# Causal masks in 32-column pieces, a split P x V and a shorter lead in a fused attention and feed-forward layer

**Profile.** One profiled execution on the slowest core, in us unless ns is written; L12 is line 12 of the kernel. 1 busy time (PEld: TensorE's weight loads), 2 busy tenths in 40 slices (PEclk: granted clock), 3 DMA queues, 4 the chain that ended last, 5 costly groups with the idle time before them and its releaser, 6 DMA issues. The chain is left out here.

```text
span 463.0 us, 12120 instructions
## 1 busy us (share of the span) xinstructions
PE 410.4 (89%) x4088; PEld 321.4 (69%) x4149; DVE 358.2 (77%) x888; ACT 298.3 (64%) x535; POOL 162.7 (35%) x302
## 2 busy tenths in 40 slices
PE   5457999999999999999999999758999999999980
PEld 4345677777777777777777766436999788888870
DVE  3237979889889889888988998577556886786776
ACT  2322787787777678768768675646677666767650
POOL 5101323423334233243243332224007347347451
PEclk9658999999999999999999999997999999999995
DMA  4775544643554454454364351000000100110112
GB/s 103 216 192 160 157 136 118 181 131 105 161 140 120 136 149 125 118 152 134 107 187 118 76 144 26 4 2 0 2 0 1 46 30 19 45 45 0 45 47 92
DMA packets 46855, 43.66 MB, mean 94 GB/s; under 512 B 5318, under 2 KB 46542, under 8 KB 46816
## 3 DMA queue, kind: packets, MB, share of 16 engines
q1 hardware_dynamic: 45952, 42.42, 32.7%
q10 hardware_dynamic: 720, 0.66, 0.6%
q0 software_dynamic: 144, 0.08, 0.2%
HBM read 11.21 MB, written 4.19 MB: 33 GB/s over the span
## 5 line engine op out<-in xcount | busy, mean ns | idle before, releaser
L775 DVE TENSOR_REDUCE nmax<-bank 128x4 f32<-128x512 f32 x192 | 130.5, 686 | 34.4 <-PE bank L317 32.9
L560 ACT ACTIVATE p<-bank 128x512 f32<-128x512 f32 x192 | 113.1, 595 | 55.3 <-PE bank L317 52.1
L317 PE MATMUL bank<-k_stk,q_stk 96*128 96x128 bf16 x768 | 76.2, 222 | 6.5 <-DVE nmax L775 2.5
L317 PE MATMUL bank<-q_stk,k_stk 99*128 99x128 bf16 x768 | 73.9, 218 | 2.2 <-DMA q_stk<-nmT 1.4
L317 PEld LDWEIGHTS bank<-k_stk,q_stk 96*128 96x128 bf16 x768 | 55.1, 99 | 28.3 <-issue 9.3
L1101 ACT ACTIVATE h_f<-bank,up_bias 128x512 f32<-128x512 f32 x64 | 44.1, 690 | 38.6 <-PE bank L1064 37.3
L1212 DVE TENSOR_TENSOR h_lo<-h_f,h_hi 128x512 fp32r<-128x512 f32 x64 | 53.1, 838 | 20.1 <-ACT h_hi L1109 20.0
L317 PEld LDWEIGHTS bank<-q_stk,k_stk 99*128 99x128 bf16 x768 | 56.5, 97 | 16.1 <-ACT p L560 0.7
L1074 PE MATMUL bank<-w_q,h_hi 128*128 128x256 f32 x256 | 66.0, 291 | 1.1 <-DVE h_lo L1212 0.9
L1074 PE MATMUL bank<-w_q,h_lo 128*128 128x256 f32 x256 | 63.8, 280 | 0.0
L317 PE MATMUL bank<-p,v_sb 128*32 128x256 f32 (+1 forms) x1024 | 54.8, 332 | 0.0
(11 more groups left out here) (143 smaller groups left out, 694.5 us busy)
## 6 DMA issues: line engine op xcount, KB each, us to landing
q_stk<-q_part SPq DMA_DIRECT2D x96, 128.0 KB, 2.4
k_stk<-k_part SPq DMA_DIRECT2D x91, 128.0 KB, 2.4
x_in<-in_L_attn_x_dram SPq DMA_DIRECT2D x16, 256.0 KB, 2.9
xr<-in_L_attn_x_dram SPq DMA_DIRECT2D x16, 256.0 KB, 2.9
out_dram<-y SPq DMA_DIRECT2D x8, 512.0 KB, 2.9
cc<-cc_low SPq DMA_DIRECT2D x32, 64.0 KB, 2.0
w_raw<-in_L_ffn_up_kernel_dram SPq DMA_DIRECT2D x1, 1024.0 KB, 5.2
w_raw<-n_L_ffn_down_kernel_dram SPq DMA_DIRECT2D x1, 1024.0 KB, 7.5
```

The costliest lines, as they stand in the source:

```text
L317: return nc.tensor.matmul(o, lhsT, rhs, start=start, stop=stop, **kw)
L560: nc.scalar.activation(dst, PS2[u % 2][:, :].rearrange("p (h q) -> p h q", h=G), ACT.Exp, scale=SCALE).then_inc(exp_done, 1)
L775: nc.vector.tensor_reduce(nmax[:, u % 3, h0:h0 + G], PS1[u % 2][:, :].rearrange("p (h k) -> p h k", h=G), axis=AX_X, op=ALU.max, negate=Tr ...
```

**Starting point.**

- median of three runs: 466.01 us
- profiled execution: 464.77 us, span 463.0 us
- TensorE matmul busy: 410.4 us (89%)
- VectorE busy: 358.2 us (77%)
- ScalarE busy: 298.3 us (64%)
- GpSimd busy: 162.7 us (35%)

**Computes.**

```python
def layer(x, ...):                        # x: (16, 256, 256) float32, 16 batches
    c_kv = x @ Wdkv.T                     # 64 latent columns
    q = heads(x @ Wdq.T @ Wuq.T)          # 16 heads of 16
    k_eff, v_eff = fold(Wdq, Wuq, Wuk), fold(Wuv, Wo)
    scores = (q @ k_eff) @ c_kv.T / 4     # (16, 256, 256) a batch
    attn = softmax(where(causal, scores, finfo.min))
    y = (attn @ c_kv) @ v_eff
    x = layernorm(x + y)
    h = gelu(x @ mxfp4(up_kernel) + up_bias)      # 1024 columns
    return layernorm(x + h @ mxfp4(down_kernel) + down_bias)
```

**Patch.** Four things change together. The mask of a diagonal unit is now written only where it is needed, in four matmuls of 32 output rows by 4 heads x 32 columns, and what lies above these blocks inside the diagonal block is covered by seven threshold rows added to the contraction of both passes (96 rows become 103 in the first and 106 in the second). P x V of a group is split in two pieces, one for each block of keys, and it alternates between two PSUM banks, of which one also serves the transposes of the maxima and the other those of y. The second pass runs three units behind the first instead of four, and the order of TensorE's and ScalarE's work around it moves with that: masks of both passes stand together right behind a piece of P x V, the transposes of the maxima come ahead of unit 1's scores, and the query projection moves from slot 0 to slot 1. TensorE's loop over batches 4 to 12 is written out. VectorE does four of the five steps that split the maxima in one row, ahead of the last normalisation.

```diff
...
 BLK = 32
 NU = NB * T // 512
 NPROD = 6
-ROWS_SET = 13
 MROW = NPROD * D
-ROWS = MROW + 3
+NTHR = 7
+SROW = MROW + NTHR
+ROWS = SROW + 3
 SCALE = float(D) ** -0.5
 EPS = 1e-5
 assert (T, C, L, H, D, F) == (256, 256, 64, 16, 16, 1024)
 K_PARTS = (0, 0, 0, 1, 1, 2)
 Q_PARTS = (0, 1, 2, 0, 1, 0)
+ROWS_SET = 6 + 2 + 6
...
 qt_y = tile(pa, "qt_y", [P, 256], F32)
-LEAD = 4
+LEAD = 3
 PS1, PS2, PROJ = bank[0:2], bank[2:4], bank[4:6]
-PV, SIDE = bank[6], bank[7]
+PV = bank[6:8]
 NM_STEPS = 5
...
     sp.dma_start(xr[b.m][:], x_v[:, bass.ds(b.n * TB, TB), :]).then_inc(xr_loaded[b.m], 16)
     sp.wait_ge(nmT_saved, b.n + 1)
-    sp.dma_start(q_stk[b.m][MROW:ROWS, :, :], nmT[:, :]).then_inc(nmax_loaded[b.m], 16)
+    sp.dma_start(q_stk[b.m][SROW:ROWS, :, :], nmT[:, :]).then_inc(nmax_loaded[b.m], 16)
 if live(i, s + 2):
     b = Batch(i, s + 2)
...
 def live(i, c):
     return i is not None or 0 <= c < NB
-def first_scores(b, u):
+def diagonal_mask(bank_of, mask):
+
+    ps = bank_of[:, :].rearrange("p (h k) -> p h k", k=P)
+    for t in range(P // BLK):
+        rows = slice(t * BLK, (t + 1) * BLK)
+        mm(ps[rows, :, rows], ident_bf[:, rows], mask[:, :, rows], stop=False, skip_group_check=True)
+
+def first_mask(b, u):
     if u == 0 and b.known == 0:
-
         pe.wait_ge(rows_set, ROWS_SET)
-        pe.wait_ge(ones_set, 3 * 16)
-    if u == 0:
-        pe.wait_ge(stk_loaded[b.m], (b.round + 1) * (16 * 2 * NPROD))
     if u >= 2 or b.after(1):
         pe.wait_ge(max_done, b.n * U + (u - 1))
+    diagonal_mask(PS1[u % 2], mask_qk)
+
+def first_scores(b, u):
+
+    if u == 0:
+        if b.known == 0:
+            pe.wait_ge(thr_set, 6 * 16)
+        pe.wait_ge(stk_loaded[b.m], (b.round + 1) * (16 * 2 * NPROD))
     qb, kb, h0, diagonal = unit(u)
+    if not diagonal:
+        if u >= 2 or b.after(1):
+            pe.wait_ge(max_done, b.n * U + (u - 1))
     ps = PS1[u % 2][:, :].rearrange("p (h k) -> p h k", k=P)
-    if diagonal:
-        mm(ps[:], ident_bf[:], mask_qk[:], stop=False, skip_group_check=True)
     for j in range(G):
-        last = mm(ps[:, j, :], q_stk[b.m][0:MROW, h0 + j, qb * P:(qb + 1) * P],
-                  k_stk[b.m][0:MROW, h0 + j, kb * P:(kb + 1) * P],
+        last = mm(ps[:, j, :], q_stk[b.m][0:SROW, h0 + j, qb * P:(qb + 1) * P],
+                  k_stk[b.m][0:SROW, h0 + j, kb * P:(kb + 1) * P],
                   start=not diagonal and j == 0, stop=j == G - 1, skip_group_check=True)
     last.then_inc(s1_ready, 1)
+def second_mask(b, u):
+
+    if u >= 2 or b.after(1):
+        pe.wait_ge(exp_done, b.n * U + (u - 1))
+    diagonal_mask(PS2[u % 2], mask_kq)
+
 def second_scores(b, u):
     if u == 0:
         pe.wait_ge(nmax_loaded[b.m], (b.round + 1) * 16)
-    if u >= 2 or b.after(1):
-        pe.wait_ge(exp_done, b.n * U + (u - 1))
     qb, kb, h0, diagonal = unit(u)
+    if not diagonal:
+        if u >= 2 or b.after(1):
+            pe.wait_ge(exp_done, b.n * U + (u - 1))
     ps = PS2[u % 2][:, :].rearrange("p (h q) -> p h q", q=P)
-    if diagonal:
-        mm(ps[:], ident_bf[:], mask_kq[:], stop=False, skip_group_check=True)
     for j in range(G):
         last = mm(ps[:, j, :], k_stk[b.m][0:ROWS, h0 + j, kb * P:(kb + 1) * P],
                   q_stk[b.m][0:ROWS, h0 + j, qb * P:(qb + 1) * P],
...
 def nmax_transposes(b):
     pe.wait_ge(nm_split, (b.n + 1) * NM_STEPS)
-    if b.after(2):
-        pe.wait_ge(yn_done, (b.n - 2) * TB + 1)
-    elif b.after(1):
-        pe.wait_ge(nmT_saved, b.n)
+    if b.after(1):
+        pe.wait_ge(yT_saved, b.n * 2 - 1)
     for t in range(TB):
-        last = nc.tensor.transpose(SIDE[:, :].bitcast(BF16)[:, t * P:(t + 1) * P],
+        last = nc.tensor.transpose(PV[0][:, :].bitcast(BF16)[:, t * P:(t + 1) * P],
                                    nm_part[:, t, :, :], ident_bf[:])
     last.then_inc(nmT_ready, 1)
-def values(b, g):
-
-    pe.wait_ge(exp_done, b.n * U + (3 * g + 3))
+def y_cols(g):
+    return slice((g % 2) * T, (g % 2) * T + T)
+
+def values_first(b, g):
+
+    pe.wait_ge(exp_done, b.n * U + (3 * g + 2))
     if g == 0:
         pe.wait_ge(v_saved, b.n + 1)
-    if g % 2 == 0 and (b.after(1) or g == 2):
-        pe.wait_ge(yT_saved, b.n * 2 + g // 2)
-    cols = (g % 2) * T
+        pe.wait_ge(nmT_saved, b.n + 1)
+    if g == 2 and b.after(1):
+        pe.wait_ge(yn_done, b.n * TB - 1)
+    ps = PV[g // 2][:, y_cols(g)]
     for j in range(G):
         h = G * g + j
-        mm(PV[BLK * j:BLK * (j + 1), cols:cols + T], v_sb[b.m][:, 0, h, :], p0[:, h, :],
+        mm(ps[BLK * j:BLK * (j + 1), :], v_sb[b.m][:, 0, h, :], p0[:, h, :],
            stop=False, skip_group_check=True)
+
+def values_second(b, g):
+
+    pe.wait_ge(exp_done, b.n * U + (3 * g + 3))
+    ps = PV[g // 2][:, y_cols(g)]
     for j in range(G):
         h = G * g + j
-        last = mm(PV[BLK * j:BLK * (j + 1), cols + P:cols + T], v_sb[b.m][:, 1, h, :], p1[:, h, :],
+        last = mm(ps[BLK * j:BLK * (j + 1), P:T], v_sb[b.m][:, 1, h, :], p1[:, h, :],
                   start=False, skip_group_check=True)
     last.then_inc(pv_ready, 1)
 def y_transposes(b, t):
-    ps = SIDE if t == 0 else PROJ[0]
+    ps = PV[1] if t == 0 else PROJ[0]
     if t == 0:
         pe.wait_ge(yT_saved, (b.n + 1) * 2)
-        if b.known is None or b.known + 1 < NB:
-            pe.wait_ge(nmT_saved, b.n + 2)
-        else:
-            pe.wait_ge(yn_done, b.n * TB - 1)
     elif b.known is None or b.known + 4 < NB:
         pe.wait_ge(xT_saved, b.n + 5)
     elif b.known + 3 < NB:
...
     old, now, nxt, far, farther = (Batch(i, s + k) for k in (-1, 0, 1, 2, 3))
     has_old, has_now, has_nxt, has_far, has_farther = (live(i, s + k) for k in (-1, 0, 1, 2, 3))
     for u in range(U):
+        second, has_second, v = ((old, has_old, u + U - LEAD) if u < LEAD else
+                                 (now, has_now, u - LEAD))
+        diagonal = unit(u)[3]
+        if u in (0, 3) and has_old:
+            values_first(old, u // 3 + 2)
+        if u in (2, 5) and has_old:
+            values_second(old, u // 3 + 2)
+        if u in (6, 9) and has_now:
+            values_first(now, u // 3 - 2)
+        if u in (8, 11) and has_now:
+            values_second(now, u // 3 - 2)
+        if u == 1 and has_now:
+            nmax_transposes(now)
+        if diagonal and has_nxt:
+            first_mask(nxt, u)
+        if diagonal and has_second:
+            second_mask(second, v)
         if has_nxt:
             first_scores(nxt, u)
-        if u == 1 and has_now:
-            nmax_transposes(now)
-        if u < LEAD and has_old:
-            second_scores(old, u + U - LEAD)
-        if u >= LEAD and has_now:
-            second_scores(now, u - LEAD)
-        if u == 0 and has_far:
+        if has_second:
+            second_scores(second, v)
+        if u == 1 and has_far:
             projection(far, wq2, 0, PROJ[1], q_ready)
         if u == 2 and has_far:
             projection(far, wk2, 1, PROJ[0], k_ready)
-        if u == 3 and has_old:
-            values(old, 2)
         if u == 4 and has_nxt:
             v_product(nxt)
         if u == 5 and has_farther:
             x_transposes(farther)
-        if u == 6 and has_old:
-            values(old, 3)
         if u == 7 and has_farther:
             down_projection(farther)
         if u == 8 and has_old:
             y_transposes(old, 0)
-        if u == 9 and has_now:
-            values(now, 0)
         if u == 10 and has_old:
             y_transposes(old, 1)
-        if u == 11 and has_now:
-            values(now, 1)
 pe.wait_ge(const_made, 2)
...
     pe.wait_ge(fold_sb, 9)
     pe.wait_ge(fold_high, 5)
-    for s in range(-2, 4):
-        step(None, s)
-    with pe.Fori(0, 3) as i:
-        for s in range(4, 7):
-            step(i, s)
-    for s in range(13, 17):
+    for s in range(-2, NB + 1):
         step(None, s)
 @block.scalar
...
         act.wait_ge(ffn_loaded, 3 * 16)
     slice_in(now.n)
 for u in range(U):
+    if u == 1 and has_now:
+        save_nmT(now)
+    if u == 0 and has_old:
+        save_yT(old, 0)
+    if u == 6 and has_old:
+        save_yT(old, 1)
     if u < LEAD and has_old:
         exponentials(old, u + U - LEAD)
     if u >= LEAD and has_now:
         exponentials(now, u - LEAD)
-    if u == 0 and has_far:
+    if u == 1 and has_far:
         hi_part(far, PROJ[1], q_ready, qp[0], q_hi)
-    if u == 0 and has_now:
-        save_nmT(now)
+    if u == 2 and has_far:
+        hi_part(far, PROJ[0], k_ready, kp[0], k_hi)
     if u == 3 and has_far:
         mid_part(far, q_r, q_rest, qp[1], q_mid)
-    if u == 2 and has_far:
-        hi_part(far, PROJ[0], k_ready, kp[0], k_hi)
     if u == 4 and has_nxt:
         save_v(nxt)
     if u == 4 and has_far:
...
                 stack_k(far)
         if u == 5 and has_farther:
             save_xT(farther)
-        if u == 6 and has_old:
-            save_yT(old, 1)
         if u == 7 and has_farther:
             save_cc(farther)
         if u == 11 and has_now:
```

(45 more changed lines are left out.)

**Estimate beforehand.** TensorE was taken to bound the attention stage: 3.5 us of old masks less 1.9 for new ones and 0.4 for the P x V split saves 1.2 us a batch, 17 us over 14 batches, giving 449 us, range 438 to 463.

**Effect.** New time over old: 1.0176, so slower.

The changed kernel takes 473.88 us (median of four runs, 472.30 to 476.32) where the kernel before takes 465.56 us (four runs, 464.65 to 466.72): the ratio is 1.0176, with a 95% interval of 1.0149 to 1.0203. It is slower by 1.5 to 2.0%, and it lies outside the forecast range of 438 to 463 us. The profiled execution has a span of 470.6 us, 7.6 us more than before.

The account below looks back on a forecast made before the run.

Parts of the forecast that it names:

- TensorE sets the pace of the attention stage: Attention stage, steady part: TensorE is the limit, busy 48 to 49 of every 50 us, and other engines wait for it.
- the change saves it time: TensorE, attention stage: 1.2 us saved a batch, from 16.8 to 15.6 us; some 14 batches gain, 17 us in all.
- Masks were put at 0.12 us each: TensorE's diagonal masks, 16 a batch: wide ones at 0.22 us (3.5 us) become narrow ones at about 0.12 us (1.9 us).
- the P x V records: TensorE's P x V pieces: 16 profile records in 0.79 us, 0.05 us each, taken as showing that four mask blocks can overlap.
- The split of P x V: TensorE's P x V in two pieces: a further start four times, costing about 0.4 us a batch.
- the shorter lead costs the path of the maxima one unit: Transposes, ScalarE's copy, transfer: lead of three takes about 1.4 us; earlier splits and transposes and mask order return about that.
- VectorE needs 14.6 us a batch: Attention stage: VectorE's 43.5 of 50 us means 14.6 us a batch, below TensorE's 15.6 us, so the saving stays.
- the written-out program gains nothing: TensorE's loop over batches: writing it out gains nothing much, because the loop's stalls are few.
- The slower case that was named: Small matmuls at P x V record price: masks save 0.3 us, split cancels it, stalls add 6 us; slower had chance 0.13.

**Why the prediction was wrong.**

The main cause of the slower time is a new wait on TensorE, 2.0 us in a batch of the steady part (1.4 to 2.1 us, in 15 of the 16 batches), ahead of its transposes of the queries' maxima. They now write a PSUM bank that ScalarE must first empty by copying half of P x V out of it, and the change also moved that copy behind two copies of the weight quantisation. With this one copy put back ahead of them, and nothing else altered, the kernel took 458.5 us instead of 473.9 us, against 466 us before the change; the wait went from 2.0 to 1.1 us and the batch period (from one batch's transposes to the next's) from 16.98 to 16.22 us.

- **That TensorE sets the pace of the attention stage, and the change saves it time.** Right in direction, and the saving was undersized: the forecast was 1.2 us a batch. The period of 16.98 us less the wait of 2.0 us leaves 15.0 us of work and small waits, where the kernel before had 16.8 us, with at most 0.2 us of waits in it: 1.7 to 1.9 us saved.
- **Where the saving was mis-sized.** Masks were put at 0.12 us each and that is what they cost: a pair holds TensorE for 0.23 us (0.06 us for the first, 0.17 us for the second), so 16 of them take 1.8 us a batch, and 3.5 - 1.8 = 1.7 us are gained against the 1.6 us forecast. The figure was partly luck: it was a choice between 0.055 us and 0.2 us (four times 0.05 us), and of the P x V records from which the 0.05 us came half stream 128 columns, no more than a mask piece. The split of P x V was booked as a cost of 0.4 us a batch and cost nothing: two pieces hold 0.70 us where the undivided product held 0.79 us. The pieces now have masks of the same shape behind them, and the change to 128 columns is paid behind the masks. Both gains are 1.7 + 0.4 = 2.1 us, a little more than the saving; that difference was not traced.
- **That the shorter lead costs the path of the maxima one unit and the earlier splits and transposes give it back, about nothing in sum.** This is the step that failed. The path was costed as a chain of VectorE, TensorE, ScalarE and a transfer, but the bank that the transposes write was not looked at, nor where ScalarE's copy of it stood. Because the transposes were also moved ahead of a unit's scores, everything behind them in TensorE's order waits with them. The wait of 2.0 us took back the whole saving.
- **That VectorE needs 14.6 us a batch and does not eat the saving up.** This failed too. VectorE came out at 46.0 / 50 x 16.98 = 15.6 us in the changed kernel, and at 47.0 / 50 x 16.22 = 15.2 us with the copy put back, where TensorE's remaining wait of 1.1 us is for VectorE's last split of the maxima. The largest part of the increase is one small operation on the quantisation's scales, 0.81 us on average where it was 0.17 us. In the trace it now starts inside GpSimd's subtraction of 1.16 us and ends when that ends (187.22 + 0.81 and 186.85 + 1.16 us in one batch); before it started near its end (165.43 us, against 164.30 + 1.16). The Trainium skill (SBUF — State Buffer, SBUF: two separate sides) says that VectorE, in a 2-port mode or with two SBUF inputs, and GpSimd take a shared pair of ports by an exclusive lock, so that one can block the other for a whole instruction. The times agree, but no run here took the meeting apart, so this is argued and not shown.
- **That the written-out program gains nothing.** True against the old loop, which showed no idle time at its turns, but the wrong comparison. With the loop kept, the changed kernel took 489.3 us, and TensorE stood idle for 6.3 and 6.6 us at two turns, in which the profile shows nothing that it waited for. Writing it out is what the longer body needs. The Trainium skill (Runtime: NRT & Kernel Launch, Instruction fetch mechanics) says that a taken branch to outside the small window already fetched has to wait for a transfer; the idle time at these turns agrees with it.
- **The start was left out of the sum.** The threshold rows make transfers of 80 and 56 KB for each of three stacks where there was one of 24 KB. TensorE waited 5.4 us instead of 2.3 us for its first latent transfer, and the first transposes of the maxima came 2.4 us later. TensorE's clock was at the 1.2 GHz level for 14 of the 30 us from 30 to 60 us, where it had been there for 6 us. No run separates the transfers from the clock. With two thirds of the threshold transfers sent later the kernel took 477.1 us, which is no help.
- **The clock was left out too.** Right after one of the waits, at 112 us, TensorE's clock fell to the 1.2 GHz level (0.29 us busy in the 2 us ahead of it), which cost 1.5 us.
- **The slower case that was named** had 472 us, near the measured time, but its mechanism was another: every small matmul as dear as a P x V record, and 0.4 us a batch of stall for the maxima. A stall for the maxima did come, five times as long and for another reason. The small matmuls were not dear beside P x V. Where they stand alone they are: with the narrow masks and threshold rows alone in the kernel before, and TensorE's program written out, the time was 478.9 us, and a mask held TensorE for 0.27 us between score matmuls against 0.22 us for the wide one. The Trainium skill (TensorEngine Tiling (Array Packing), Key Properties) says that a change of tiling mode drains TensorE; the additional 0.1 us at each change agrees.

The profiled executions differ by 7.6 us: 2.4 us in the start, 3.5 us in the 15 batches (1.5 us of it the fall of the clock at 112 us) and 1.7 us behind the last transposes. In that last part the clock was at its lower level for about 17 us between 300 and 350 us, against 7 us before; that fits the 1.7 us, but no run isolates it.

The copy explains 15.4 us of the 25 us between forecast and result, and not all. With it put back the profiled execution is 6.2 us shorter than before the change, where 17 us were forecast: 2.3 us are missing in the start, 1.5 us behind the last transposes, and about 7 us in the batches, whose period is 16.2 us and not 15.6 us. What holds it at 16.2 us stays open. With TensorE's transposes moved behind the scores as well, the kernel took 461.8 us with a period of 16.16 us, VectorE was busy for 46.8 of 50 us, and TensorE waited for VectorE to read a bank of scores instead; so the remaining wait of 1.1 us was not simply there to be had.

**What to carry to other kernels.**

Before a matmul is moved to another PSUM bank or forward in TensorE's order, look up which engine empties that bank and what stands ahead of that copy in its order: a copy that is late by 2 us, in an engine that is idle for a quarter of the attention stage (ScalarE, 36.8 of 50 us busy), can undo a saving on the one that is full. Put matmuls of 32 output columns next to others of that shape, since each change of shape cost about 0.1 us here; a mask of four such blocks then held TensorE for 0.06 us. A longer loop body should be run once with the loop and once written out.

**What was not expected of the hardware.**

- Four matmuls of 32 output columns and 128 streamed ones hold TensorE for 0.06 us together when others of their shape follow, for 0.17 us when matmuls of 128 output columns follow, and with another 0.1 us ahead of them when such matmuls stand there as well.
- With 96 more matmuls and weight loads a batch (weight loads in all rose from 4,149 to 4,917), the turns of a three-batch loop went from free to 6.3 and 6.6 us of idle time, with the granted clock at 0.50 in the 6 us from then on.
- Of the fifteen waits of 1.4 to 2.1 us three were followed within 3 us by a fall of the granted clock to 0.50 (behind 112, 282 and 298 us). Only the first of them shows as a longer batch period.
